# Transposes of the new state behind the candidate gate's input products in a graph-layer slot

## What was changed

In `gates`, the call of `between()` moves from in front of the three products into `ps_in` to behind them.

```diff
                         products(ps_r, 0, [(w_rec, rec), (w_in, inp)]).then_inc(r_mm, 1)
-                        between()
                         if not first:
                             pe.wait_ge(pre_done, s)
                         products(ps_in, 2, [(w_in, inp)]).then_inc(in_mm, 1)
+                        between()
                         if not first:
                             pe.wait_ge(z_act, s)
                         products(ps_z, 1, [(w_rec, rec), (w_in, inp)]).then_inc(z_mm, 1)
```

## What the kernel has to compute

```python
def _gru_cell(m, h, w_ih, w_hh, b_ih, b_hh):
    gi = m @ w_ih.T + b_ih
    gh = h @ w_hh.T + b_hh
    i_r, i_z, i_n = jnp.split(gi, 3, axis=-1)
    h_r, h_z, h_n = jnp.split(gh, 3, axis=-1)
    r = sigmoid(i_r + h_r)
    z = sigmoid(i_z + h_z)
    n = tanh(i_n + r * h_n)
    return (1.0 - z) * n + z * h
A = (adj != 0).astype(x.dtype)
h = x
for l in range(5):
    m = jnp.einsum('bnd,de->bne', h, weight[l])
    agg = jnp.einsum('bij,bid->bjd', A, m)
    h = _gru_cell(agg, h, w_ih, w_hh, b_ih, b_hh)
...
x = x + gnn(layernorm(x)); x = x + ffn(layernorm(x))
```

## Baseline

| | |
|---|---|
| time, median of 3 runs | 868.39 us (865.77 to 869.36) |
| the profiled execution: time (its span) | 866.1 us |
| TensorE matmuls busy | 801.3 us, 93% |
| VectorE busy | 662.4 us, 76% |
| ScalarE busy | 460.1 us, 53% |
| GpSimd busy | 291.3 us, 34% |
| 340 to 440 us: TensorE busy | 97.64 of 100 us, granted clock 0.98 |
| 440 to 540 us: TensorE busy | 100.00 of 100 us, granted clock 1.00 |

### Profiler output for the unedited kernel

One profiled execution on the slowest core, in us unless ns is written; L12 is line 12 of the kernel. 1 busy time (PEld: TensorE's weight loads), 2 busy tenths in 40 slices (PEclk: granted clock), 3 DMA queues, 4 the chain that ended last, 5 costly groups with the idle time before them and its releaser, 6 DMA issues. The chain is left out here.

```text
span 866.1 us, 12669 instructions
## 1 busy us (share of the span) xinstructions
PE 801.3 (93%) x3711; PEld 653.2 (75%) x3711; DVE 662.4 (76%) x1392; ACT 460.1 (53%) x722; POOL 291.3 (34%) x293
## 2 busy tenths in 40 slices
PE   4899999999999999999999999999999978887883
PEld 2688888887788888887888888888888867665662
DVE  5788767778976776888776778866666666899897
ACT  2444444486344445863444468544444327988872
POOL 5226000006870000089500001840000033788886
PEclk9899999999999999999999999999999967999997
DMA  9922223122612223134213221221001028464433
GB/s 304 331 93 86 68 90 108 68 92 68 206 67 91 98 78 115 61 97 157 91 67 109 91 96 55 91 68 37 18 18 36 0 74 230 141 180 142 121 91 92
DMA packets 73375, 89.29 MB, mean 103 GB/s; under 512 B 4404, under 2 KB 57094, under 8 KB 73350
## 3 DMA queue, kind: packets, MB, share of 16 engines
q1 hardware_dynamic: 68870, 76.51, 27.2%
q0 software_dynamic: 2880, 10.49, 4.0%
q10 hardware_dynamic: 1600, 2.00, 0.6%
HBM read 74.44 MB, written 14.55 MB: 103 GB/s over the span
## 5 line engine op out<-in xcount | busy, mean ns | idle before, releaser
L454 PE MATMUL ps_agg<-a_mat,nat_hi 128*128 128x512 f32 x640 | 251.2, 392 | 0.0
L454 PE MATMUL ps_agg<-a_mat,nat_lo 128*128 128x512 f32 x640 | 249.6, 390 | 0.0
L454 PEld LDWEIGHTS ps_agg<-a_mat,nat_hi 128*128 128x128 f32 x640 | 120.6, 188 | 24.9
L454 PEld LDWEIGHTS ps_agg<-a_mat,nat_lo 128*128 128x128 f32 x640 | 120.5, 188 | 24.8
L718 DVE SCALAR_TENSOR_TENSOR cand<-ps_hn,bias_hh,cand 128x512 f32<-128x512 f32 x80 | 60.0, 750 | 74.3 <-ACT cand L604 73.8
L635 ACT ACTIVATE hT_hi<-hT 128x512 fp32r<-128x512 f32 x64 | 40.5, 632 | 139.7 <-DVE hT L760 139.7
L391 POOL DMA_DIRECT2D x_dram<-xbuf x6 | 5.7, 943 | 317.9 <-DVE xbuf L684 317.9
L620 ACT ACTIVATE cand<-cand,bias_ih 128x512 f32<-128x512 f32 x80 | 58.0, 725 | 97.0 <-DVE cand L721 97.0
L604 ACT ACTIVATE cand<-ps_r,bias_rz 128x512 f32<-128x512 f32 x80 | 55.0, 688 | 81.8 <-PE ps_r L472 80.8
L768 DVE TENSOR_TENSOR hT_lo<-hT,hT_hi 128x512 fp32r<-128x512 f32 x64 | 48.1, 752 | 43.8 <-ACT hT_hi L635 43.8
L472 PE MATMUL ps_in<-agg_hi,w_cur 128*128 128x512 f32 x160 | 70.1, 438 | 0.0
(11 more groups left out here) (204 smaller groups left out, 1758.1 us busy)
## 6 DMA issues: line engine op xcount, KB each, us to landing
a_raw<-in_adj_dram SPq DMA_DIRECT2D x52, 512.0 KB, 3.3
w_cur<-wc_dram SPq DMA_DIRECT2D x38, 384.0 KB, 3.6
a_next<-in_adj_dram SPq DMA_DIRECT2D x12, 512.0 KB, 7.1
xn<-in_x_dram SPq DMA_DIRECT2D x8, 512.0 KB, 3.9
xbuf<-in_x_dram POOLq DMA_DIRECT2D x8, 512.0 KB, 4.3
z_in<-z_dram SPq DMA_DIRECT2D x8, 512.0 KB, 4.3
w_raw<-in_L_ffn_W_dram SPq DMA_DIRECT2D x32, 128.0 KB, 2.2
z_res<-z_dram SPq DMA_DIRECT2D x8, 512.0 KB, 4.6
```

Source lines behind the costliest of these rows:

```text
L454: mm = nc.tensor.matmul(ps_agg[h][:], part[lane][:, k, :], a_mat[lane][:, k, half(h)], start=(k == 0 and part is nat_hi), stop=(k == KB - ...
```

## Measured

About level: a run takes 0.34% less time than it did.

The changed kernel took 865.08 us (863.93 to 865.28, 5 runs) against 868.14 us (865.77 to 869.36, 5 runs) for the kernel before. The ratio is 0.9966 with a 95% interval of 0.9953 to 0.9979. The kernel is faster in both, by 3.1 us in the first and by 1.5 us in the second.

The account below looks back on a forecast made before the run. The prediction took TensorE to set the time in the 80 graph-layer slots. Its terms, 1.2 + 0.7 + 0.6 + 0.4 = 2.9 us, of which it kept 2.4, took 868.39 us to 866.0 us, range 863.0 to 869.0 us.

Parts of the forecast that it names:

- The change only moves waits; ordinary slots don't move: Ordinary graph-layer slots: TensorE's matmuls run without a gap, so exchanging two queue blocks removes and adds nothing; slack 1.2 us.
- The feared loss of 0.3 us in forty aggregations: Aggregations: without the slack, a 0.3 us wait in each of 40 gives 880 us; slower by over 0.5% had chance 0.05.
- The three short waits for the PSUM tile: TensorE's three waits for a low half of the state, in front of transposes, vanish: 1.2 us.
- The two waits of about 2 us for a late state: TensorE's two waits in front of transposes shrink by at most 0.68 us each; counted as 0.7 and 0.4 us.
- the wait for the low half of the tokens: Behind one of the two long waits, these tokens come just too late for the aggregation, so 0.4 us is counted there.
- Less work at the slow clock: Behind one long wait TensorE ran slow, 1.6 us lost; three products done early save about 0.6 us of that.
- four terms of 2.9 us: Gains at the three short and two long waits and the slow stretch: 1.2 + 0.7 + 0.6 + 0.4 us.
- less 0.5 us for which no reason was given: Of the whole sum of 2.9 us the prediction kept 2.4 us.

Follow-up runs that it names:

- the second: The changed kernel timed once more against the kernel before, beside the kernel with the new order only in first slots: 864.30 against 865.84 us, ratio 0.9981.

## Afterwards

### Why the prediction was right, and which terms were off

The main cause of the gain: in the first slot of each pair of graphs TensorE stood for a moment in front of the transposes, because VectorE was still reading the PSUM tile that they overwrite (its `hT_lo` at line 674). In the kernel before:

```profile
202.16 0.39 PE L472 MATMUL ps_r<-agg_hi,w_cur 128*128 128x512 f32 x1
202.20 0.69 DVE L674 TENSOR_TENSOR hT_lo<-ps_t,hT_hi 128x512 fp32r<-128x512 f32 x1
202.94 0.66 PE L442 MATMUL ps_t<-ident,hT 128*128 128x128 f32 x4 [0.39 <-DVE hT_lo L674]
```

Three candidate products, 0.68 us of work, now run in that time, and the transposes follow them without a gap:

```profile
203.50 0.39 PE L472 MATMUL ps_in<-agg_hi,w_cur 128*128 128x512 f32 x1
203.74 0.60 PE L442 MATMUL ps_t<-ident,hT 128*128 128x128 f32 x4
```

With the new order in these slots alone the short waits were gone and each such slot took 8.65 instead of 9.27 us, 1.9 us in all. That kernel was timed at 0.9987 (0.9978 to 0.9996) and 0.9993 (0.9984 to 1.0002) of the kernel before. With the new order everywhere but in these slots it was 1.0003 (0.9994 to 1.0011).

- **The change only moves waits; ordinary slots don't move.** Right. Fifteen ordinary slots took 123.76 us before and 123.74 us after. The low half of the transposed state, which the aggregation reads, was 1.28 us early, where 1.2 us had been forecast. The feared loss of 0.3 us in forty aggregations isn't there.
- **The three short waits for the PSUM tile give 1.2 us.** Right in kind and too small: they gave 1.9 us, the largest term. The forecast took the idle time in the row's bracket, 0.39 us, for the cost. The bracket counts from the end of the last matmul, but matmuls are pipelined. From start to start it was 0.78 us (202.16 to 202.94) where 0.227 us is the pace, so 0.55 us was lost there and some 0.05 us more in the matmuls just behind (0.41 us from the transposes to the next one, against 0.36 us in an ordinary slot).
- **The two waits of about 2 us for a late state give 0.7 + 0.4 us.** Too large. They gave 0.2 us each: their slots took 10.19 and 10.18 us, where the one that ran at full clock had taken 10.37 us. The wait for the state did fall by nearly 0.68 us (1.98 to 1.31 us), but the wait for the low half of the tokens that had been forecast for one site came at both. It cost 0.45 us: 0.57 us from start to start and then 0.34 us, where 0.227 us is the pace.
- **Less work at the slow clock saves 0.6 us.** Not a property of the order. One of these two waits in the profile of before was followed by a stretch at granted clock 0.54, and that slot took 11.96 us against 10.37. The other was not, nor was either one in the two profiles of the kernel with only the first slots changed, which had the same idle times of 1.98 us. The kernel before, profiled again, was without it too, behind waits of 1.4 us.
- **The sum.** 2.4 us was forecast, 866.0 us: four terms of 2.9 us, less 0.5 us for which no reason was given. By the traces the change gives 1.9 + 0.4 = 2.3 us against the first profile of the kernel before, its slow stretch left out. Against its second profile it gives 1.2 us (510.12 against 508.90 us from the first slot to the 62nd): there a VectorE subtraction that helps to make the state late was shorter (1.88 against 2.61 us), and the slots with the two waits took only 9.77 us. Both profiles of the changed kernel have it long. The runs gave 3.1 us and then 1.5 us. That the sum came near is luck in part: the term of the short waits was 0.7 us too small, the other three 1.3 us too large.

What stays open is the exact size. Most of the 3.1 us of the first comparison comes from the five runs of the kernel before: their median is 868.14 us, with three of the five above 868 us. In three later sets it took 866.00, 865.89 and 865.84 us, with 2 of 66 runs above 868 us. The changed kernel took 865.08 and 864.30 us. The profiles of the kernel before differ in two things: the length of that subtraction, worth 0.6 us at each of two sites, and the slow clock, 1.6 us once. How often each occurs was not measured. The stretch ahead of the first slot varies too, from 34.9 to 37.4 us over all eight profiles.

### What to carry to other kernels

Price a stall of a pipelined engine from start to start against its usual pace, not by the idle time shown: here 0.39 us of idle time went with 0.6 us of loss. When work is moved in front of a wait, follow the awaited thing on to its next user, because a chain of fixed length behind it (4.01 us here) takes back what is saved beyond its slack. Look too at what stands behind it in the queues of the other engines: with the transposes moved behind the six update-gate products too, a subtraction that waited 0.84 us for their copy held up VectorE's statistics, and a gain of 0.2% became a loss of 0.1% (866.70 against 866.00 us). When a change touches eighty slots, try it on the few that wait, since three of them may be all of it.

### What the runs showed of the hardware

- A VectorE subtraction of two SBUF tiles took 2.59 to 2.62 or 1.88 us instead of 0.69 us beside GpSimd's add of two SBUF tiles (1.3 us), by when that add began. This stood in the same places in all eight traces, twice in each. Where the subtraction was 0.73 us shorter, TensorE waited 0.59 us less for the state. In the long case the subtraction was recorded as begun 0.74 us ahead of the add; what held it until then isn't shown.
- TensorE's granted clock fell to 0.54 behind one idle time of 1.98 us and stayed at 1.00 behind five others of 1.98 or 1.99 us. Behind an idle time of 2.44 us near the end of the graph layers four transposes took 1.08 or 1.09 us in five traces and 0.63 us in three.
